# Seven stage borders of a two-layer cross-attention and feed-forward kernel, reordered in one change

## The chip, the cores and the metric

One core of a Trainium2 chip. The metric is the device time of one execution of the whole program in microseconds (us). TensorE is PE in the rows, VectorE DVE, ScalarE ACT, GpSimd POOL and SyncE, which only issues transfers here, SP.

## The reference, cut to what matters

Two batches of 256 tokens, width 512, and a context of two times 512 rows. Four blocks follow one another, each adding to `x`:

```python
x = x + fake_quant_matmul(layernorm(x), ctx)      # q = clip(round(v / s + z), 0, 255), (q - z) * s on both sides
x = x + ffn(layernorm(x))                         # NF4 weights: code[q] * absmax per 64, 512 -> 1792 -> 512, silu(g) * u
x = x + attention(layernorm(x), ctx)              # 32 heads over 8 key heads of 128; keys and values of ctx AND of the
                                                  # normalised x (768 rows); rms_norm of q and k; softmax; Wo
x = x + moe(layernorm(x))                         # shared expert 512 wide (4 units) + 16 experts of 128, top 2 of a softmax
```

## The kernel before

All 512 tokens sit on 128 partitions in four tiles (`TT` = 4), the width in four blocks of 128 (`KD` = 4). Each engine runs its own list of instructions in the order in which they are written, and semaphores are the only link between the lists. So the order written by hand decides which instruction stands behind which wait. Precision comes from splitting each operand in a high and a low float16 half ("hi" is a copy by ScalarE, line 429; "lo" a subtraction by VectorE) and multiplying three of the four pairs (`product`, line 723: three matmuls per block `k`).

- *Start.* SP issues x, the four quantisation scalars, then the context, the weights of values and keys and the first codes. VectorE computes seven small parameters `qp` (lines 1149 to 1157), then `layernorm`: four `bn_stats` (1092), four aggregations (1095), variance plus epsilon (1097), `rsqrt` (1066 to 1081), four normalised tiles (1104). ScalarE scales them (438), VectorE rounds them and splits context and weights, and TensorE begins.
- *`rsqrt`* makes an inverse root from a bit-trick seed and three Newton rounds, eleven small dependent operations. It serves every layer normalisation, the keys' root mean square (`key_rms`, one for each of 12 key tiles) and the queries' (`query_rms`, two for each group). Inside attention it is a generator: `advance` puts a few steps between the other instructions of a step, and what is left runs ahead of step 2.
- *Feed-forward.* 14 units of 128 inner columns, two to a `pair`, seven pairs. ScalarE evaluates six curves of the 4-bit codes for each unit (480), VectorE combines them in six terms of two halves each (1131, `combine_term`, d = 0 to 5). TensorE: gate and up of unit 2i (777), a key projection of the context (723), down of 2i (784), gate and up of 2i+1, key transposes (796), down of 2i+1. `activate` (1203) is VectorE's product of silu(gate) and up, which the down matmuls wait for; for unit 2i it stands behind term d = 3 of unit 2i+1. In pair 0 there are no keys yet, and values of the context are projected instead.
- *Third normalisation and own keys.* TensorE transposes the normalised tiles into four banks, ScalarE and VectorE split them block by block (`ln_lo`, line 1283), and TensorE waits for all four blocks before it projects keys, values and the first queries of the tokens (`project_keys`, `project_queries`).
- *Attention.* 8 key heads (`g`), 16 steps each (four query heads by four token tiles). A step: TensorE's score (936, 937), VectorE's row maximum (1345) and its negation (1354), ScalarE's exponential (656) and high copy, GpSimd's low half (423), a transposing transfer by SP (361). With fixed delays behind it come probabilities times values (`attend`), the split of that output (`out_hi`, `out_lo`, line 1364), the output projection, and VectorE's sum into `x_res` (`add_attention`, 1372). A score waits for the exponential two steps back. Between them TensorE projects the queries of the next group, whose weights VectorE splits in `wq_lo` (1291). Before the first score TensorE runs half the queries of group 1 (`next_queries(1, 0, range(2))`).
- *Tail of attention.* Steps 16 to 28 hold only the delayed work. At step 22 VectorE runs the whole normalisation of token tiles 0 and 1, and behind step 28 that of tiles 2 and 3. The split weights of the second expert (`expert_hi(1, 1)` at step 13 of the last group on ScalarE, `expert_lo(1, 1)` on VectorE ahead of step 16) are prepared here too; SP loads them behind the first transpose of the last group.
- *Experts.* 20 units. TensorE: gate and up of expert e (24 matmuls), output of e-1 (12 matmuls). VectorE for each: the product (1457), the low half of the weights of e+2 (1377), the low half of the product (1461), four sums of expert e-1 (1451). After expert 0 VectorE works the whole router (1469 to 1501) before it takes up expert 1.

## Time and profile before

| | us |
|---|---|
| median of 3 runs | 1020.98 (1018.81 to 1023.42) |
| the profiled execution | 1017.93 |
| its span | 1015.9 |
| TensorE busy | 918.7 (90%) |
| VectorE busy | 780.9 (77%) |
| ScalarE busy | 621.7 (61%) |
| GpSimd busy | 216.4 (21%) |
| mean granted clock of TensorE | 0.983 of full |

A share of busy time is a mean over stages with different limits. What TensorE's idle time is made of, and at which place in the program it lies, is in the view of waits and in the order of time.

### The profile page before, as it was taken

The numbers are of one execution on the slowest core, as the hardware profiler recorded it, in microseconds if no ns is written. First come the engines' busy times: TensorE is split into PE (matmuls) and PEld (weight loads), VectorE is DVE, ScalarE is ACT, GpSimd is POOL, SyncE is SP. The second block draws the span as 40 slices with busy tenths as digits, with TensorE's granted clock in tenths as the row PEclk, the third lists the DMA queues.
The fourth block names the chain that finished last, engine by engine and source line by source line (L and its number), as shares of the span: only waits on it lengthen the run. The fifth ranks groups of instructions, "written<-read, shape, count | busy, mean of one in ns | idle before, by whom it ended". The sixth has DMA issues, their size and how long they took to land.

```text
span 1015.9 us, 14316 instructions
## 1 busy us (share of the span) xinstructions
PE 918.7 (90%) x4248; PEld 448.2 (44%) x4248; DVE 780.9 (77%) x1441; ACT 621.7 (61%) x896; POOL 216.4 (21%) x145
## 2 busy tenths in 40 slices
PE   0798989999989978999999999999998867899998
PEld 0343433444345444454554545454454424344443
DVE  4899798988766455878778887878878775776776
ACT  3675897787446557777676676767566733333331
POOL 0000000000000005544444445454445520000000
PEclk9999999999999989999999999999999998999999
DMA  7522333323201008886767766776688860232201
GB/s 293 174 64 92 102 102 108 96 90 93 73 0 63 1 1 166 166 161 124 166 130 151 158 124 145 165 150 126 118 144 183 170 187 23 72 122 93 93 31 42
DMA packets 221588, 115.86 MB, mean 114 GB/s; under 512 B 203632, under 2 KB 203632, under 8 KB 221552
## 3 DMA queue, kind: packets, MB, share of 16 engines
q1 hardware_dynamic: 221552, 115.41, 47.5%
q8 instruction: 19, 0.31, 0.1%
q14 instruction: 17, 0.14, 0.0%
HBM read 64.01 MB, written 1.05 MB: 64 GB/s over the span
## 4 chain that ended last, share of the span: by engine, by line
issue 60%; POOL 19%; PE 15%; DVE 3%; ACT 1%; DMA 0%; POOLq 0%; SPq 0%; DVEq 0%; ACTq 0%
POOL arena L423 19%; PE psum L723 15%; ACT arena L429 1%; DMA arena<-wo 0%; DVE arena L1451 0%; DVE arena L1372 0%; POOLq L422 0%; DVE bn L1092 0%; DVE arena L1457 0%; SPq L361 0%; DVE arena L1377 0%; DVE arena L1495 0%; DVE arena L1104 0%; DVE arena L1461 0%; ACT arena L691 0%
## 5 line engine op out<-in xcount | busy, mean ns | idle before, releaser
L723 PE MATMUL psum<-arena 128*128 128x512 f16 x2640 | 604.4, 383 | 46.5 <-DVE arena L1364 8.6
L723 PEld LDWEIGHTS psum<-arena 128*128 128x128 f16 (+1 forms) x2640 | 255.2, 98 | 361.9 <-issue 58.9
L423 POOL TENSOR_TENSOR arena<-arena 128x768 f16<-128x768 f32 x128 | 214.9, 1679 | 605.7 <-ACT arena L429 605.7
L429 ACT ACTIVATE arena<-arena 128x768 f16<-128x768 f32 (+2 forms) x212 | 192.9, 925 | 88.5 <-DVE arena L1457 68.8
L656 ACT ACTIVATE arena<-psum,neg_max,rq_now 128x768 f32<-128x768 f32 x128 | 126.6, 989 | 115.4 <-DVE neg_max L1354 112.8
L1345 DVE TENSOR_REDUCE row_max<-psum 128x1 f32<-128x768 f32 x128 | 122.2, 954 | 69.9 <-PE psum L937 69.4
L1131 DVE SCALAR_TENSOR_TENSOR arena<-arena 128x768 f32<-128x768 f32 x168 | 148.9, 953 | 4.6 <-ACT arena L480 4.0
L936 PE MATMUL psum<-arena 128*128 (+1 forms) x384 | 133.0, 382 | 3.2 <-ACT arena L656 3.1
L480 ACT ACTIVATE arena<-arena,curve_b 128x1536 f32<-128x1536 int32 (+1 forms) x84 | 127.7, 1566 | 3.5 <-DVE arena L1131 2.7
L429 ACT ACTIVATE arena<-psum 128x512 f16<-128x512 f32 (+3 forms) x126 | 72.4, 586 | 89.4 <-PE psum L723 70.8
L777 PE MATMUL psum<-arena 128*128 128x512 f32 x224 | 105.8, 628 | 10.9 <-DVE arena L1131 10.9
L937 PE MATMUL psum<-arena 128*128 (+1 forms) x384 | 105.2, 274 | 0.0
L1372 DVE SCALAR_TENSOR_TENSOR arena<-psum,inv_sum,arena 128x512 f32<-128x512 f32 x128 | 95.5, 746 | 8.5 <-PE psum L723 6.1
L777 PEld LDWEIGHTS psum<-arena 128*128 128x128 f32 x224 | 44.3, 200 | 70.7 <-issue 53.3
L1377 DVE SCALAR_TENSOR_TENSOR arena<-arena 128x1536 f16<-128x1536 f32 x20 | 35.6, 1780 | 37.2 <-ACT arena L429 37.2
L936 PEld LDWEIGHTS psum<-arena 128*128 (+1 forms) x384 | 40.2, 105 | 47.2 <-ACT arena L656 5.0
L1451 DVE SCALAR_TENSOR_TENSOR arena<-psum,combine,arena 128x512 f32<-128x512 f32 x80 | 54.3, 744 | 0.0
L784 PE MATMUL psum<-arena 128*128 128x512 f32 x112 | 51.0, 598 | 2.4 <-DVE arena L1203 2.4
L937 PEld LDWEIGHTS psum<-arena 128*128 (+1 forms) x384 | 37.7, 98 | 14.4 <-issue 0.3
L877 PEld LDWEIGHTS psum<-ones,arena 128*128 128x128 f32 x256 | 35.0, 198 | 5.1 <-ACT arena L656 0.3
L784 PEld LDWEIGHTS psum<-arena 128*128 128x128 f32 x112 | 20.7, 190 | 25.3 <-issue 22.5
L877 PE MATMUL psum<-ones,arena 128*128 128x1 f32 x256 | 31.5, 244 | 0.0
(117 smaller groups left out, 557.2 us busy)
## 6 DMA issues: line engine op xcount, KB each, us to landing
arena<-experts SPq DMA_DIRECT2D x20, 768.0 KB, 4.3
arena<-codes SPq DMA_DIRECT2D x14, 768.0 KB, 6.3
arena<-absmax SPq DMA_DIRECT2D x28, 384.0 KB, 5.1
arena<-wq SPq DMA_DIRECT2D x8, 1024.0 KB, 6.0
arena<-wo SPq DMA_DIRECT2D x16, 512.0 KB, 4.6
arena<-ctx_t SPq DMA_DIRECT2D x1, 2048.0 KB, 12.3
arena<-wv SPq DMA_DIRECT2D x1, 2048.0 KB, 17.0
arena<-ctx SPq DMA_DIRECT2D x2, 1024.0 KB, 19.4
```

The costliest lines, as they stand in the source:

```text
L423: pool.tensor_tensor(lo, probs[n % 2], hi, ALU.subtract).then_inc(probs_split, 1)
L429: nc.scalar.activation(o, i, ACT.Copy, scale=scale).then_inc(done, 1)
L480: nc.scalar.activation(target[name], source[name], ACT.Abs if name == "bend" else ACT.Square, scale=CURVES[name][0], bias=curve_b[:, f:f + ...
L656: nc.scalar.activation(probs[n % 2], SCORE[n % 2], ACT.Exp, scale=rq_now[:, h * TT + s:h * TT + s + 1], bias=neg_max[:, n % 4:n % 4 + 1], ...
L723: m = nc.tensor.matmul(o, lhs(a, k), rhs(b, k), start=first and n == 0, stop=last and n == total - 1)
L777: m = nc.tensor.matmul(o, w0[b][:, c + k * P:c + (k + 1) * P], xnT32[:, k, :], start=k == 0, stop=k == KD - 1)
L784: m = nc.tensor.matmul(DOWN[t], h0[b][:, t * P:(t + 1) * P], w0[b][:, 2 * D:3 * D], start=first, stop=True, skip_group_check=True)
L936: nc.tensor.matmul(o[:, 0:CTX], q, key_head(KTc[kb], g, b * CTX, CTX), start=p == 0, stop=p == parts - 1)
L937: m = nc.tensor.matmul(o[:, CTX:KEYS], q, key_head(KTl[kb], g, b * (KEYS - CTX), KEYS - CTX), start=p == 0, stop=p == parts - 1)
L1131: vec.scalar_tensor_tensor(o[:, r], in0[:, r], scalar, in1[:, r], op0, op1).then_inc(terms_combined, 1)
L1345: m = step.did(vec.tensor_reduce(row_max[:, c], SCORE[n % 2], AX, ALU.max))
L1372: vec.scalar_tensor_tensor(x_res[:, s, :], PROJ[h % 2], inv_sum[:, c:c + 1], x_res[:, s, :], ALU.mult, ALU.add)\
```

## The change

Nine edits, in the order of the program:

1. The seven quantisation parameters move into `layernorm`, between the statistics and the variance sum (`middle=quant_params`).
2. `rsqrt` has nine operations instead of eleven: other constants, a Newton round, then one step of third order.
3. In a pair's first half `activate` stands behind term 4 instead of term 3.
4. The first key projection of the own rows waits for the split of each block `k` by itself.
5. `next_queries(1, 0, ...)` on TensorE and both `wq_lo(1, ...)` on VectorE move behind the first score and its negated maximum.
6. The second expert's load moves from the first to the last step of the last group, its high half behind ScalarE's last `out_hi`, its low half behind `ln_lo`.
7. The last normalisation is a generator: tiles 0 and 1 run three operations a step from step 21 on, and the first statistics of tile 2 ahead of step 28's sum.
8. For expert 1 the low half of the product and the sums of expert 0 come ahead of the low half of expert 3's weights.
9. VectorE takes up expert 1 in the middle of the router, behind the eight maxima and their indices.

```diff
@@ first transfers and ScalarE @@
                     if n == 0 and last:
                         sp.wait_ge(q_projected, KVH * GROUP)
                         load_expert(0, 0)
+                    if n == STEPS - 1 and last:
                         load_expert(1, 1)
...
-                    if n in (7, 13) and not has_q:
-                        expert_hi(n // 8, n // 8)
+                    if n == 7 and not has_q:
+                        expert_hi(0, 0)
...
                 if S is not None:
                     out_hi(S, (n - OUT) // GROUP)
-
+            expert_hi(1, 1)
@@ TensorE @@
-            pe.wait_ge(ln_hi, 2 + KD)
-            pe.wait_ge(ln_ready, 2 + KD)
+            def normed(k):
+                pe.wait_ge(ln_hi, 2 + k + 1)
+                pe.wait_ge(ln_ready, 2 + k + 1)
...
-                project_keys(z, own_rows(t))
+                if t == 0:
+                    project_keys(z, own_rows(t), wait_for=normed)
+                else:
+                    project_keys(z, own_rows(t))
...
-            next_queries(1, 0, range(2))
...
                     outputs(g, n, first)
+                    if first and n == 0:
+                        next_queries(1, 0, range(2))
@@ VectorE: rsqrt @@
-                for r in range(3):
+                for scale in (-RSQRT_A, RSQRT_S):
...
-                    n = step.did(vec.scalar_tensor_tensor(t, y, -0.5, y, ALU.mult, ALU.mult))
+                    n = step.did(vec.scalar_tensor_tensor(t, y, scale, y, ALU.mult, ALU.mult))
...
-                    if r < 2:
-                        n = step.did(vec.scalar_tensor_tensor(y, t, 1.5, y, ALU.add, ALU.mult))
-                vec.scalar_tensor_tensor(y, t, 1.5, y, ALU.add, ALU.mult).then_inc(done, 1)
+                    if scale < 0:
+                        n = step.did(vec.scalar_tensor_tensor(y, t, RSQRT_B, y, ALU.add, ALU.mult))
+                    else:
+                        n = step.did(vec.scalar_tensor_tensor(t, t, -1.25 / RSQRT_S, t, ALU.add, ALU.mult))
+                yield
+                step.wait(n)
+                vec.scalar_tensor_tensor(y, t, 1.875, y, ALU.add, ALU.mult).then_inc(done, 1)
@@ VectorE: layernorm becomes layernorm_steps, a generator with a yield behind each operation @@
+                middle()
                 step.wait(last)
                 n = step.did(vec.tensor_scalar(ln_v[:, c], mv[:, c, 1], LN_EPS, None, ALU.add))
...
+            def layernorm(tiles=range(TT), to=xn, middle=lambda: None):
+                run(layernorm_steps(tiles, to, middle))
...
             dve.wait_ge(x_loaded, 16)
-            layernorm()
+            layernorm(middle=quant_params)
@@ VectorE: pair @@
-                    if d == 3:
+                    if d == 4:
                         activate(2 * i, 0)
@@ VectorE: attention @@
-            wq_lo(1, 0)
-            wq_lo(1, 1)
...
                     negate_maximum(n, m)
+                    if first and n == 0:
+                        wq_lo(1, 0)
+                        wq_lo(1, 1)
@@ VectorE: tail @@
-            expert_lo(1, 1)
+            front, back = layernorm_steps(range(2), xn_last), layernorm_steps(range(2, TT), xn_last)
             for n in range(STEPS, LAST):
                 outputs(KVH - 1, n)
-                if n == STEPS + 6:
+                if n == STEPS + 4:
                     dve.wait_ge(attn_added, STEPS * KVH - 2 * GROUP)
-                    layernorm(range(2), xn_last)
+                if n > STEPS + 4:
+                    for _ in range(3):
+                        next(front, None)
+                if n == LAST - 2:
+                    run(front)
+                    dve.wait_ge(attn_added, STEPS * KVH - GROUP)
+                    next(back)
             dve.wait_ge(attn_added, STEPS * KVH)
-            layernorm(range(2, TT), xn_last)
+            run(back)
             ln_lo(2 + KD, LN_BANK2)
+            expert_lo(1, 1)
@@ VectorE: experts @@
+                def halves():
+                    dve.wait_ge(e_h_hi, e + 1)
+                    vec.tensor_tensor(e_hT[c % 2][1], e_h[c % 2], e_hT[c % 2][0], ALU.subtract).then_inc(e_h_split, 1)
+                    if add:
+                        add_expert(e - 1, lambda t: combine[:, t, bass.ds(e - 1, 1)])
+
+                early = isinstance(e, int) and e == 1
+                if early:
+                    halves()
                 if split:
                     expert_lo(e + 2, (c + 2) % 4)
...
                 n = step.did(vec.max_index(top8i[:, t, :], top8[:, t, :], rprob[:, t, :]))
+            dve.wait_ge(consts_ready, 3)
+            expert(1, 1)
...
-            expert(1, 1)
```

## Rows read from the trace of the kernel before

**Rows 1.** TensorE's waits over the whole span: in total, how often, the longest (us).

```profile
PE psum L723 <- issue: 7.3, 6, 3.6
...
PE psum L723 <- DVE arena L1372: 6.4, 5, 2.2
PE psum L713 <- DVE arena L1104: 5.6, 2, 5.2
```

**Rows 2.** Transfers issued up to 60 us; last column: us to landing.

```profile
arena<-wv SPq DMA_DIRECT2D x1, 2048.0 KB, 17.0
...
arena<-x SPq DMA_DIRECT2D x1, 1024.0 KB, 5.9
```

**Rows 3.** Order of time at the start (start us, duration us), VectorE.

```profile
10.47 0.16 DVE L1149 RECIPROCAL qp<-quant_in 128x1 f32<-128x1 f32 x1 [10.47 <-DMA quant_in<-quant]
...
11.17 2.46 DVE L1092 BATCH_NORM_STATS2 bn<-arena 128x6 f32<-128x512 f32 x4
...
13.95 0.17 DVE L1097 TENSOR_SCALAR ln_v<-mv 128x4 f32<-128x4 f32 x1
14.15 0.17 DVE L1066 TENSOR_SCALAR ln_t<-ln_v 128x4 int32<-128x4 int32 x1
```

**Rows 4.** Order of time in pair 0, VectorE and TensorE.

```profile
78.96 7.04 DVE L1131 SCALAR_TENSOR_TENSOR arena<-arena 128x768 f32<-128x768 f32 x8
...
86.74 3.67 PE L784 MATMUL psum<-arena 128*128 128x512 f32 x8 [1.98 <-DVE arena L1203]
91.31 7.13 PE L777 MATMUL psum<-arena 128*128 128x512 f32 x16 [0.91 <-DVE arena L1131]
```

**Rows 5.** Order of time in the loop of pairs, VectorE and TensorE.

```profile
176.13 0.69 DVE L1203 SCALAR_TENSOR_TENSOR arena<-psum,arena 128x512 f32<-128x512 f32 x1 [1.84 <-PE psum L777]
...
191.61 0.69 DVE L1203 SCALAR_TENSOR_TENSOR arena<-psum,arena 128x512 f32<-128x512 f32 x1 [0.70 <-PE psum L777]
...
198.14 8.83 PE L777 MATMUL psum<-arena 128*128 128x512 f32 x16 [2.09 <-DVE arena L1131]
```

**Rows 6.** Order of time at the third normalisation, ScalarE, VectorE and TensorE.

```profile
300.90 2.04 ACT L429 ACTIVATE arena<-psum 128x512 f16<-128x512 f32 x4
...
302.02 2.48 DVE L1283 TENSOR_TENSOR arena<-psum,arena 128x512 f16<-128x512 f32 x4
...
304.60 7.03 PE L723 MATMUL psum<-arena 128*128 128x512 f16 x24 [3.59 <-issue]
```

**Rows 7.** Order of time ahead of the first score, TensorE and VectorE.

```profile
369.20 2.05 PE L723 MATMUL psum<-arena 128*128 128x512 f16 x6 [3.21 <-DVE arena L1291]
...
367.82 2.36 DVE L1291 SCALAR_TENSOR_TENSOR arena<-arena 128x1024 f16<-128x1024 f32 x2
...
374.73 0.96 DVE L1345 TENSOR_REDUCE row_max<-psum 128x1 f32<-128x768 f32 x1 [4.46 <-PE psum L937]
```

**Rows 8.** Order of time at one root step of the last group.

```profile
775.75 1.55 DVE L1073 SCALAR_TENSOR_TENSOR rq_t<-rq_next 128x8 f32<-128x8 f32 x1
...
775.63 1.64 POOL L423 TENSOR_TENSOR arena<-arena 128x768 f16<-128x768 f32 x1 [0.73 <-ACT arena L429]
```

**Rows 9.** Order of time in the tail of attention, ScalarE and TensorE.

```profile
813.74 2.20 ACT L429 ACTIVATE arena<-arena 128x1536 f16<-128x1536 f32 x2
...
831.95 0.60 ACT L429 ACTIVATE arena<-psum 128x512 f16<-128x512 f32 x1 [6.88 <-PE psum L723]
...
837.59 4.40 PE L723 MATMUL psum<-arena 128*128 128x512 f16 x12 [4.38 <-DVE arena L1364]
...
848.02 1.97 PE L713 MATMUL psum<-ident,arena 128*128 128x128 f32 x8 [5.16 <-DVE arena L1104]
```

**Rows 10.** Order of time at the first experts, TensorE and VectorE.

```profile
873.56 8.62 PE L723 MATMUL psum<-arena 128*128 128x512 f16 x39 [3.38 <-DVE arena L1451]
...
870.48 1.76 DVE L1377 SCALAR_TENSOR_TENSOR arena<-arena 128x1536 f16<-128x1536 f32 x1 [2.07 <-ACT arena L429]
...
875.39 0.68 DVE L1457 SCALAR_TENSOR_TENSOR arena<-psum,arena 128x512 f32<-128x512 f32 x1
```

More of the change, by code:

```diff
@@ L34 @@
 ROUND = 12582912.0
-RSQRT_SEED = 1597463007.0
+RSQRT_SEED = 1597299968.0
+RSQRT_A, RSQRT_B = 0.5188419818878174, 1.519423484802246
+RSQRT_S = (3.0 / 8.0) ** 0.5
 NF4_LEAD = 0.04431173950433731
@@ L786, in down, with project_keys @@
                 m.then_inc(down_done, 1)
-            def project_keys(z, src, banks=(KV0, KV1)):
+            def project_keys(z, src, banks=(KV0, KV1), wait_for=lambda k: None):
                 for h in range(2):
-                    product(banks[h], src, lambda b, k: w_k[b][:, k, h * 512:(h + 1) * 512], range(KD), k_projected)
+                    product(banks[h], src, lambda b, k: w_k[b][:, k, h * 512:(h + 1) * 512], range(KD), k_projected,
+                            wait_for=wait_for if h == 0 else lambda k: None)
             def transpose_keys(z, banks, buf=0):
@@ L1087, in _, with layernorm_steps @@
             ln_rstd = 0
-            def layernorm(tiles=range(TT), to=xn):
+            def layernorm_steps(tiles, to, middle=lambda: None):
                 c = slice(tiles[0], tiles[-1] + 1)
-                n = [step.did(vec.bn_stats(bn[:, t, :], x_res[:, t, :])) for t in tiles]
+                n = []
+                for t in tiles:
+                    n.append(step.did(vec.bn_stats(bn[:, t, :], x_res[:, t, :])))
+                    yield
                 for t in tiles:
@@ L1095, in layernorm @@
                     last = step.did(vec.bn_aggr(mv[:, t, :], bn[:, t, :]))
+                    yield
+                middle()
                 step.wait(last)
                 n = step.did(vec.tensor_scalar(ln_v[:, c], mv[:, c, 1], LN_EPS, None, ALU.add))
+                yield
                 step.wait(n)
-                run(rsqrt(ln_r[:, c], ln_v[:, c], ln_t[:, c], ln_rstd_ready))
+                yield from rsqrt(ln_r[:, c], ln_v[:, c], ln_t[:, c], ln_rstd_ready)
+                yield
                 nonlocal ln_rstd
@@ L1146, in ctx_values_lo, with quant_params @@
                 values_lo(z, ctx_values(0, z), ctx_values(1, z), VALUE_BANKS[z])
-            dve.wait_ge(quant_loaded, 64)
-            step.did(vec.reciprocal(qp[:, 0:1], quant_in[:, 0:1]))
-            step.did(vec.reciprocal(qp[:, 1:2], quant_in[:, 2:3]))
-            step.did(vec.tensor_scalar(qp[:, 2:3], quant_in[:, 1:2], -1.0, 128.0, ALU.mult, ALU.add))
-            step.did(vec.tensor_scalar(qp[:, 3:4], quant_in[:, 3:4], -1.0, 128.0, ALU.mult, ALU.add))
-            step.did(vec.tensor_tensor(qp[:, 4:5], quant_in[:, 0:1], quant_in[:, 2:3], ALU.mult))
-            step.wait()
-            n = step.did(vec.tensor_tensor(qp[:, 6:7], qp[:, 2:3], qp[:, 3:4], ALU.mult))
-            step.wait(n)
-            vec.tensor_scalar(qp[:, 5:6], qp[:, 6:7], float(D), None, ALU.mult).then_inc(quant_ready, 1)
+            def quant_params():
+                dve.wait_ge(quant_loaded, 64)
+                step.did(vec.reciprocal(qp[:, 0:1], quant_in[:, 0:1]))
+                step.did(vec.reciprocal(qp[:, 1:2], quant_in[:, 2:3]))
+                step.did(vec.tensor_scalar(qp[:, 2:3], quant_in[:, 1:2], -1.0, 128.0, ALU.mult, ALU.add))
+                step.did(vec.tensor_scalar(qp[:, 3:4], quant_in[:, 3:4], -1.0, 128.0, ALU.mult, ALU.add))
+                step.did(vec.tensor_tensor(qp[:, 4:5], quant_in[:, 0:1], quant_in[:, 2:3], ALU.mult))
+                step.wait()
+                n = step.did(vec.tensor_tensor(qp[:, 6:7], qp[:, 2:3], qp[:, 3:4], ALU.mult))
+                step.wait(n)
+                vec.tensor_scalar(qp[:, 5:6], qp[:, 6:7], float(D), None, ALU.mult).then_inc(quant_ready, 1)
             dve.wait_ge(x_loaded, 16)
-            layernorm()
+            layernorm(middle=quant_params)
             def quantise(o, v, done):
@@ L1457, in expert @@
                 vec.scalar_tensor_tensor(e_h[c % 2], bank[5 + 2 * (c % 2)], INV, e_gate[c % 2], ALU.mult, ALU.mult).then_inc(e_h_ready, 1)
+                def halves():
[6 more added lines that the diff above has]
+                    halves()
                 if split:
                     expert_lo(e + 2, (c + 2) % 4)
-                dve.wait_ge(e_h_hi, e + 1)
-                vec.tensor_tensor(e_hT[c % 2][1], e_h[c % 2], e_hT[c % 2][0], ALU.subtract).then_inc(e_h_split, 1)
-                if add:
-                    add_expert(e - 1, lambda t: combine[:, t, bass.ds(e - 1, 1)])
+                if not early:
+                    halves()
             expert(0, 0, add=False)
```

6 lines of the change are left out of this document (3 added, 3 removed).

## The prediction

> **What bounds the kernel now.** I read the waits of TensorE first, because TensorE is the engine that has work nearly everywhere, and only time in which it stands still can be won back without taking work away. The view lists few large waits, and none is spread over the loops: most sit where one stage hands over to the next [rows 1]. Then I read the order of time around each of these places, TensorE's rows beside VectorE's and ScalarE's, to see what ends the wait last. The bracket behind a row is the idle time before it and what ended it; a row without one follows its predecessor at once. TensorE's clock is at one of two levels, and a row of matmuls shows which: 16 fp32 matmuls take 7.13 us at 2.4 GHz [rows 4] and 8.83 us where part of them ran at 1.2 GHz [rows 5].
>
> All terms below are against the profiled execution: 1017.93 us, of which the span is 1015.9 and 2.03 lie around it. The median of the three runs is 1020.98, which is 3.05 above it.
>
> **The parts, one by one.**
>
> *Start.* VectorE's first instruction waits for the four quantisation scalars until 10.47, works seven small ones, and starts the statistics at 11.17; the sum of variance and epsilon comes at 13.95 [rows 3]. The activations lie in the same queue ahead of the scalars and land 5.9 us after their issue, the first of all, so by about 7 us. With the parameters put behind the statistics, these run from 7 to 10 under the wait, and the variance sum comes at about 11.2: 2.75 saved. Each root loses two dependent small operations; one such step takes 0.20 (13.95 to 14.15), so 0.40 per root. Together 3.15. What could take its place is the weight load: issued in the first microseconds, it lands 17.0 later [rows 2], about when ScalarE would now want it, near 20.6. I take 3.15, bounds 1.5 (that load late by as much as it is early now) and 3.3. The next normalisation has TensorE waiting for it too, in the smaller of the two waits of line 713 (5.6 in all, 5.2 the longest, [rows 1]), so 0.4 more: 3.55.
>
> *Activation of the gate one term later, in the first half of a pair.* In the loop VectorE waits 1.84 for TensorE at this place [rows 5]; one term earlier fills it. But the next place where it waits for TensorE, the second activation, already has 0.70 of slack and only gets more, and from there on nothing changes: one term, two key halves, one term, and TensorE starts the next gate after 2.09. So the loop period stays, and I cost its gain at nothing. The delayed activation is hidden by the key projection, which stands between gate and down; without that cover it would cost one term, 1.76 (a quarter of the 7.04 of eight, [rows 4]). Pair 0 has no such cover: there the down matmuls wait 1.98 for this very activation, until 86.74. They would start at 88.5 and end, after their 3.67, at 92.2, where the next gate now starts at 91.31: a loss of 0.9. The idle time before them grows to 3.74. After an idle 3.59 elsewhere, 24 matmuls took 7.03 [rows 6], where at the full clock they take about 5.3 (39 in 8.62, [rows 10]): 1.7 for the lower clock. Part of it would lie in the idle time; I take 1.4. Pair 0 costs 2.3, bounds 0.5 and 2.6. In pair 1 the shorter root is on the path once, 0.4 back. Net loss 1.9.
>
> The Trainium skill's page TensorE: Matmul & The Clock Gate (Part 1) says the lower clock is the default and activity releases it; by that rule too, a longer stall in pair 0 is paid twice. The trace agrees, by the 7.03.
>
> *Third normalisation, waits per block.* TensorE waits for all four pieces until 304.60; ScalarE has copied the first from 300.90, and VectorE subtracts from 302.02, four in 2.48 [rows 6]. Two roots ahead of it are shorter, 0.8, but ScalarE's first copy ends near 301.5, so the first piece is ready at 302.1; later pieces come every 0.62, and three matmuls take 0.65. TensorE starts 2.45 earlier, and with only 1.2 idle the lower clock (1.7) goes too: 4.15. Bounds 2.0 and 4.5. Afterwards TensorE works without a break until 366, where the wait of [rows 7] begins, so nothing takes it back.
>
> *First score ahead of the next queries.* TensorE waits 3.21 for the split of the second query weights, which VectorE does from 367.82 in two of together 2.36; only then come the last squares and the score, and VectorE's first maximum starts at 374.73 [rows 7]. The score needs only the keys' split, done at 367.8, so it starts 1.3 earlier and skips the 2.05 of the query matmuls. But the first half of the weight split (1.2) now stands behind the maximum (0.96) and its negation (0.2), TensorE waits about 2.4 for it, and the second score stands behind nine query matmuls. The second exponential, on which the fourth score waits, comes 0.3 to 3 earlier, by the clock TensorE has after these gaps. I take 1.5, bounds a loss of 1 and a gain of 3.
>
> The Trainium skill's page SBUF — State Buffer (Who interferes with whom) speaks against this move: a VectorE instruction with two SBUF inputs and a GpSimd one that reads SBUF exclude each other for a whole instruction. A small root step took 1.55 beside GpSimd's 1.64 [rows 8]. If the moved split met it, this term would fall to about nothing; but GpSimd's first subtraction needs an exponential and a copy of ScalarE first, and by then the split is about done.
>
> *Roots inside attention.* Here the price of a step is not 0.20 alone: one that meets GpSimd takes 1.5 [rows 8]. The steps that are left over run at the third score of a group and delay the output sums, for which TensorE waits five times, 6.4 in all [rows 1]. Two steps less at each: five times 0.4, so 2.0. Bounds 0 (if the next wait takes it) and 6.4 (all those waits gone).
>
> *Second expert's load, high and low half moved back.* ScalarE's two copies of 2.20 at 813.74 are one of the probabilities and this expert's; without the latter everything in the last steps comes about 1.3 earlier [rows 9]. The low half moves from VectorE's tail to where it is hidden by the first expert's 24 matmuls (5.3 against its 1.76). The load leaves the place where the transposes of the last group begin; TensorE's waits without releaser are 7.3 in all, of which 3.6 are the third normalisation's [rows 1], so at most 3.7 is to be had. I take 0.5, bounds 0 and 1.5, since most of it recurs in other stages.
>
> *Last normalisation spread.* TensorE's last output projection waits 4.38 for a split that stands behind half the normalisation [rows 9]. ScalarE's piece of it is ready at 832.55, so 831.25 with the 1.3; behind one sum (0.75) and the split itself the matmuls start at 832.8 instead of 837.59: 4.8. The root's steps now stand between the last sums, three a step: 1.5 lost. Behind the last sum one statistics instruction (0.64) and two root steps fall away: 1.0 won. The transposes then start near 843.7 instead of 848.02: 4.3 with the 1.3, bounds 2.5 and 6.
>
> *Experts.* TensorE waits 3.38 for the first sum of expert 0, behind the whole router [rows 10]. With expert 1 and this sum pulled into the router, that wait goes. But the rest of the router still precedes expert 2: VectorE reaches it at 874.3 instead of 875.39, since only one wait of 2.07 for ScalarE's copy goes and short ones of about 1.0 come. From there to the first sum that TensorE needs it is 5.9 (the product and two more of about 0.7, the wait of 2.07, the split of 1.76), so TensorE goes on at 880.2. Before, it would have come there at 881.4 (873.56 and 36 matmuls of 0.22), so it waits about 2 one expert later than now. Gain 1.2, bounds 0 and 3.4.
>
> **Sum.** 3.55 − 1.9 + 4.15 + 1.5 + 2.0 + 0.5 + 4.3 + 1.2 = 15.3. 1017.93 − 15.3 = 1002.6; set on the median, 1005.7.
>
> **The rivals.**
> - *Handed back.* ScalarE's and VectorE's chains set the pace behind every border: first score, roots and load give nothing, the tail 2.5, the third normalisation 2.0, the start 1.5 less. Gain: 2.05 − 1.9 + 2.0 + 2.5 + 1.2 = 5.9, time 1015. For it: the new waits of 2.4 and 2.1 that I found behind two of the borders. Against: the long unbroken run after the third normalisation.
> - *The clock comes with it.* In the loop a gate starts after 2.09 idle and takes 8.83 [rows 5], and three more do the same, where 7.13 is the time at the full clock; in pair 0 an idle 1.98 was without effect [rows 4]. If the shifted starts keep the clock up, 1.7 × 4 = 6.8 more: 999.
> - *Slower: the activation stalls every pair.* If the down matmuls waited for it in all seven pairs as in pair 0, the price is 7 × (1.76 + 1.7) = 24.2, with 17.6 of gains elsewhere: 1028. It decides the sign from 2.5 per pair. Against it: in the loop VectorE waits for TensorE at this point, not the reverse [rows 5].
> - *Nothing arrives.* The borders trade one wait for another throughout: 1019, within 0.5%.
>
> **How the numbers follow.** Forecast 0.60; clock 0.13; handed back 0.18; nothing arrives 0.06; slower 0.03. A measurement of this kernel tells about 0.5% (5 us) from no change. Faster means under 1015.9: forecast, clock and five sixths of handed back, 0.88. Same: 0.09. Slower: 0.03. The range reaches from the clock's case to handed back: 998 to 1015.
>
> **What would show it.** The variance sum of line 1097 near 11.2, not 13.95. In pair 0 a wait of about 3.7 ahead of the down matmuls; in the loop the same period, with TensorE's 2.09, and VectorE's idle time moved to the second activation. No wait over 1.3 at the third normalisation. VectorE's first maximum 3 to 5 us nearer to the end of the key splits, and a new wait of TensorE for the weight split. The idle 4.38 of the tail under 1.2. A wait of about 2 ahead of expert 2's output matmuls. The prediction is wrong if the loop's period moves, or if the time behind a border is handed back before the next.

## The result: 996.0 us, below the range that was given

The kernel after takes 996.04 us (median of four runs, 994.60 to 996.91), the kernel before, run beside it, 1020.74 (1018.81 to 1023.42). The ratio is 0.9755, with a 95% interval of 0.973 to 0.978: 2.4% faster. Forecast were 1005.7 and a range of 998 to 1015. The sign was right, the size was not: the time lies 2 us under the lower end. The profiled execution of after took 994.60, 992.7 of it the span, 23.2 less than the span of before.

**Where the time came from.** The same row of TensorE is looked up in both traces, border by border; the first column of differences shows by how much it starts earlier, the second what the stage behind the last border added, the third the terms of the prediction.

| up to | before | after | earlier by | gained in it | forecast |
|---|---|---|---|---|---|
| first gate matmuls | 72.55 | 68.53 | 4.02 | 4.02 | 3.55 |
| transposes of the third norm | 299.10 | 295.26 | 3.84 | −0.18 | −1.9 |
| squares of the own keys | 351.22 | 343.44 | 7.78 | 3.94 | 4.15 |
| squares of group 1 | 423.65 | 413.42 | 10.23 | 2.45 | 1.5 |
| last scores, row with idle 1.63 | 806.06 | 787.69 | 18.37 | 8.14 | 2.5 |
| transposes of the last norm | 848.02 | 824.72 | 23.30 | 4.93 | 4.3 |
| end of the span | 1015.9 | 992.7 | 23.2 | −0.1 | 1.2 |

Six terms are near theirs, or off by less than 2. One is not: the groups of attention gave 8.14 where 2.0 for the roots and 0.5 for the load stood.

TensorE's waits after (total, times, longest), which answer to [rows 1]:

```profile
PE psum L780 <- DVE arena L1156: 10.0, 5, 2.1
...
PE psum L726 <- DVE arena L1318: 5.9, 7, 2.7
PE psum L787 <- DVE arena L1230: 4.8, 3, 3.7
PE psum L716 <- DVE arena L1125: 4.6, 1, 4.6
...
PE psum L726 <- DVE arena L1397: 3.7, 6, 1.8
PE psum L726 <- issue: 3.5, 4, 1.6
```

The 3.6 of the third norm is no longer among the waits on issue, and the waits for the output sums (L1397, L1372 before) fell from 6.4 to 3.7. The low half of the query weights (L1318) is waited for 5.9 in all, about as much as before (L1291: 5.6, the longest 3.2); its longest is now the 2.7 behind the first score. L1230 is the activation, and its 3.7 is the new wait of pair 0. The first line, five waits of 2.1 in the loop over pairs, is as it was.

The borders, in order of time (start, duration, engine, line; in brackets the idle time before and what ended it). VectorE at the start, the rows of [rows 3]:

```profile
10.54 0.16 DVE L1175 RECIPROCAL qp<-quant_in 128x1 f32<-128x1 f32 x1 [1.75 <-DMA quant_in<-quant]
...
11.24 0.16 DVE L1116 TENSOR_SCALAR ln_v<-mv 128x4 f32<-128x4 f32 x1
```

The scalars still arrive at 10.5, but the statistics are done by then, and the variance sum comes at 11.24 instead of 13.95. TensorE in pair 0, at the third norm, at the first score and in the tail, for [rows 4], [rows 6], [rows 7] and [rows 9]:

```profile
84.46 3.67 PE L787 MATMUL psum<-arena 128*128 128x512 f32 x8 [3.72 <-DVE arena L1230]
...
194.29 8.83 PE L780 MATMUL psum<-arena 128*128 128x512 f32 x16 [2.09 <-DVE arena L1156]
...
298.51 5.34 PE L726 MATMUL psum<-arena 128*128 128x512 f16 x24 [1.34 <-DVE arena L1310]
...
360.05 1.02 PE L883 MATMUL psum<-ones,arena 128*128 128x1 f32 x8 [1.85 <-DVE arena L1245]
360.93 0.38 PE L944 MATMUL psum<-arena 128*128 128x512 f16 x1
...
364.73 1.86 PE L726 MATMUL psum<-arena 128*128 128x512 f16 x4 [2.66 <-DVE arena L1318]
...
814.60 0.81 PE L726 MATMUL psum<-arena 128*128 128x512 f16 x3 [0.84 <-DVE arena L1389]
...
824.72 1.97 PE L716 MATMUL psum<-ident,arena 128*128 128x128 f32 x8 [4.63 <-DVE arena L1125]
...
858.17 2.14 PE L726 MATMUL psum<-arena 128*128 128x512 f16 x9 [2.48 <-DVE arena L1486]
```

At the third norm the 3.59 became 1.34, and the 24 matmuls take 5.34, not 7.03. The loop's row is the one of [rows 5], unchanged. The tail's 4.38 became 0.84, and the experts' wait moved one expert on and fell from 3.38 to 2.48 ([rows 10]).

**Inside attention.** The place that decided it, step 10 of a group, before and after. Before, VectorE and GpSimd:

```profile
571.50 0.96 DVE L1345 TENSOR_REDUCE row_max<-psum 128x1 f32<-128x768 f32 x1 [0.84 <-PE psum L937]
572.37 0.76 DVE L1073 SCALAR_TENSOR_TENSOR rq_t<-rq_next 128x8 f32<-128x8 f32 x1
573.06 0.20 DVE L1354 TENSOR_SCALAR neg_max<-row_max,rq_now 128x1 f32<-128x1 f32 x1
...
575.06 0.96 DVE L1345 TENSOR_REDUCE row_max<-psum 128x1 f32<-128x768 f32 x1 [0.45 <-PE psum L937]
575.94 1.05 DVE L1081 SCALAR_TENSOR_TENSOR rq_next<-rq_t,rq_next 128x8 f32<-128x8 f32 x1
576.91 0.20 DVE L1354 TENSOR_SCALAR neg_max<-row_max,rq_now 128x1 f32<-128x1 f32 x1
...
571.47 1.64 POOL L423 TENSOR_TENSOR arena<-arena 128x768 f16<-128x768 f32 x1 [2.35 <-ACT arena L429]
575.33 1.64 POOL L423 TENSOR_TENSOR arena<-arena 128x768 f16<-128x768 f32 x1 [2.21 <-ACT arena L429]
```

After:

```profile
561.60 0.16 DVE L1095 SCALAR_TENSOR_TENSOR rq_next<-rq_t,rq_next 128x8 f32<-128x8 f32 x1
562.40 0.96 DVE L1370 TENSOR_REDUCE row_max<-psum 128x1 f32<-128x768 f32 x1 [0.65 <-PE psum L945]
563.40 0.21 DVE L1379 TENSOR_SCALAR neg_max<-row_max,rq_now 128x1 f32<-128x1 f32 x1
...
562.67 1.65 POOL L426 TENSOR_TENSOR arena<-arena 128x768 f16<-128x768 f32 x1 [2.21 <-ACT arena L432]
```

Before, the eleventh step of the root (L1081) stands in step 10 between the row maximum and its negation, on which the exponential waits. GpSimd's split of the last probabilities runs from 575.33 to 576.97. The root step begins in it and ends at 576.99: it takes 1.05 for its 0.17. The step a turn earlier, 572.37 to 573.13, ends likewise with the split that ends at 573.11. After, the root is through at 561.76, ahead of step 10, and the negation follows its maximum at once. At step 2 it is another thing. The second root's last steps and the copy of its result (L1319) run ahead of that score's row maximum, though nothing holds them:

```profile
547.38 0.16 DVE L1073 SCALAR_TENSOR_TENSOR rq_t<-rq_next 128x8 f32<-128x8 f32 x1
...
547.77 0.17 DVE L1081 SCALAR_TENSOR_TENSOR rq_next<-rq_t,rq_next 128x8 f32<-128x8 f32 x1
547.97 0.17 DVE L1319 TENSOR_SCALAR rq_now<-rq_next 128x8 f32<-128x8 f32 x1
548.07 0.96 DVE L1345 TENSOR_REDUCE row_max<-psum 128x1 f32<-128x768 f32 x1
```

The three steps and the copy take 0.7 there. After, one step and the copy are left, and the maximum still follows them without a wait, in all eight groups:

```profile
534.94 0.16 DVE L1095 SCALAR_TENSOR_TENSOR rq_next<-rq_t,rq_next 128x8 f32<-128x8 f32 x1
535.13 0.17 DVE L1346 TENSOR_SCALAR rq_now<-rq_next 128x8 f32<-128x8 f32 x1
535.23 0.96 DVE L1370 TENSOR_REDUCE row_max<-psum 128x1 f32<-128x768 f32 x1
```

The change did not clear every place of this kind. In steps 0, 1 and 9 of a group one root step stands between the maximum and its negation as before, and meets a split in six or seven of the eight groups of after; step 1 is the dearest (1.40 to 1.65 in six groups):

```profile
531.30 0.96 DVE L1370 TENSOR_REDUCE row_max<-psum 128x1 f32<-128x768 f32 x1
532.17 1.58 DVE L1083 SCALAR_TENSOR_TENSOR rq_t<-rq_next 128x8 f32<-128x8 f32 x1
533.68 0.20 DVE L1379 TENSOR_SCALAR neg_max<-row_max,rq_now 128x1 f32<-128x1 f32 x1
...
532.10 1.64 POOL L426 TENSOR_TENSOR arena<-arena 128x768 f16<-128x768 f32 x1 [2.37 <-ACT arena L432]
```

What moving these steps behind the negation would give was not tested.

### The profile page after: what moved, and what is told of

It is laid out like the page before. It is cut to its first block, busy times and chain, and to the rows that moved or that the text cites. A ratio compares the mean times of both kernels' runs of the same rounds, so it can differ in the third digit from the quotient of the medians.

```text
span 992.7 us, 14225 instructions
## 1 busy us (share of the span) xinstructions
PE 912.3 (92%) x4248; PEld 447.4 (45%) x4248; DVE 763.0 (77%) x1375; ACT 619.7 (62%) x896; POOL 213.2 (21%) x145
## 3 DMA queue, kind: packets, MB, share of 16 engines
HBM read 64.01 MB, written 1.05 MB: 66 GB/s over the span
## 4 chain that ended last, share of the span: by engine, by line
PE 69%; DVE 14%; ACT 6%; issue 5%; DMA 3%; SPq 1%; DVEq 0%; ACTq 0%
PE psum L726 48%; PE psum L780 7%; PE psum L944 6%; PE psum L945 3%; DVE arena L1156 3%; PE psum L787 2%; PE psum L883 2%; DVE row_max L1370 2%; ACT arena L483 2%; ACT arena L432 1%; DMA arena<-wo 1%; SPq L363 1%; ACT arena L509 1%; DVE arena L1397 1%; DVE arena L1162 1%
## 5 line engine op out<-in xcount | busy, mean ns | idle before, releaser
L426 POOL TENSOR_TENSOR arena<-arena 128x768 f16<-128x768 f32 x128 | 211.7, 1654 | 588.5 <-ACT arena L432 588.5
L1397 DVE SCALAR_TENSOR_TENSOR arena<-psum,inv_sum,arena 128x512 f32<-128x512 f32 x128 | 95.5, 746 | 9.2 <-PE psum L726 6.2
```

Of the source, the lines that this page charges most:

```text
L426: pool.tensor_tensor(lo, probs[n % 2], hi, ALU.subtract).then_inc(probs_split, 1)
L1397: vec.scalar_tensor_tensor(x_res[:, s, :], PROJ[h % 2], inv_sum[:, c:c + 1], x_res[:, s, :], ALU.mult, ALU.add)\
```

## The experiments

Two stretches are read in nearly every run: **attention**, from TensorE's first squares of group 1 to its row with the idle 1.63 (before 382.41, after 374.27), and pair 0. Ratios are to runs of the kernel before in the same series.

**Count or place.** Theory A: the two steps that fall at step 2 and step 10 cost a turn of GpSimd each, and place decides. Theory B, the prediction's: a step is worth its own 0.2. Three kernels tell them apart.

The short root alone, in the kernel before:

```
-                for r in range(3):
+                for scale in (-RSQRT_A, RSQRT_S):
...
-            PER_GROUP = STEPS + 2 + 2 * 10
+            PER_GROUP = STEPS + 2 + 2 * 8
```

> The kernel before with the nine-step inverse root alone. Theory A, that inside attention the two dropped steps are worth a turn of GpSimd each (the eleventh step stood between a row maximum and its negation at step 10, the last ones ahead of step 2): the stretch from the second group's start to the attend of the last tile (424.5 to 806.1 in the kernel before) shortens by 7 to 8 us, and the start, pair 1 and the third normalisation give 0.4 + 0.4 + 0.4 + 0.8, so 9 to 10 us in all, a time near 1011. Theory B, that the steps are worth only their own 0.2 us as in the prediction, and the rest of the attention gain came from the moved first score and the moved load: 4 us in all, a time near 1016.5.

Measured: 1008.94, ratio 0.988 [0.981, 0.995], so about 12 less where Theory A had 9 to 10, with an interval from 5 to 19; attention 373.41, 9.0 less.

The long root put back into the kernel after (the reverse of that diff):

> The changed kernel with the eleven-step inverse root put back, all else kept. Theory A: 9 to 10 us slower than the changed kernel, near 1005.5, with the waits of 0.7 for line 1389 and 0.9 for the sums back in each group. Theory B: 4 us slower, near 1000.

Measured: 1008.13, ratio 0.9854 [0.9799, 0.9909], 12.1 above the 996.04 of after, more than either theory said; attention 382.30, all of the gain gone, and the waits of 0.66 and 0.86 to 2.19 are back.

The kernel before, its root uncut, but one step more behind the negation, so that none is left for step 2 or step 10:

```
                     negate_maximum(n, m)
-                    advance(2)
+                    advance(3)
```

> The kernel before with all eleven root steps, but three instead of two of them issued right behind the negated maximum, so that none is left for step 2 or step 10 of a group. If it is the place of the last steps that costs (theory A), attention shortens by 5 to 8 us and the time is near 1014. If it is their number (each step 0.2 us of VectorE), nothing changes: 1020.5.

Measured: 1007.64, ratio 0.9871 [0.9818, 0.9923]; attention 372.69, 9.7 less, with all eleven steps. Place alone gives what the short root gave, so Theory B falls. (In step 1 another root step stands there in this kernel and still meets a split, 1.43 for 1.61.)

**Which place.** `advance(3 if n >= 8 else 2)` and `advance(3 if n < 8 else 2)` in the same line.

> The kernel before, with eleven-step roots; only in the second half of each attention group three root steps instead of two follow the negation of the row maximum, so that the last root step no longer falls to step 10. Theory A (each of the two late root steps makes the attention wait, and place decides): about half of the 9.7 that moving both gave, 4 to 6 between the start of group 1 and the last attention row, and the negation of step 10 no longer has an instruction ahead of it. Theory A2 (only one of the two places costs): either all of the 9 or nothing here, and the reverse in the companion kernel. Theory B (an instruction less on the path is worth its own 0.2): no more than 1 here.

> The companion: only in the first half of each attention group three root steps follow the negation, so that the last root step no longer falls to step 2. Theory A: 4 to 6 in the same stretch, and this and its companion add up to the 9.7 of both. Theory A2: all or nothing, the reverse of its companion. Theory B: no more than 1.

Measured: 1017.09, ratio 0.9937 [0.9899, 0.9976], attention 375.99, 6.4 less; and 1018.02, ratio 0.9941 [0.9919, 0.9964], attention 378.63, 3.8 less. Together 10.2 against the 9.7 of both at once: both places cost, though of the steps that were moved away by the rows only the one of step 10 met a split. "A turn of GpSimd each" is shown for that one alone, and why step 2 is worth 3.8 stays open. With step 10 clean, the copy at the head of the groups (L1319) no longer meets a split either: 168 ns on the mean of the eight between 425 and 640, where before and placed_step2 show 530 and 581. In the second kernel step 10 still reads as before:

```profile
573.69 0.96 DVE L1345 TENSOR_REDUCE row_max<-psum 128x1 f32<-128x768 f32 x1 [0.46 <-PE psum L937]
574.57 1.05 DVE L1081 SCALAR_TENSOR_TENSOR rq_next<-rq_t,rq_next 128x8 f32<-128x8 f32 x1
575.55 0.20 DVE L1354 TENSOR_SCALAR neg_max<-row_max,rq_now 128x1 f32<-128x1 f32 x1
```

In the first it is clean:

```profile
577.51 0.16 DVE L1081 SCALAR_TENSOR_TENSOR rq_next<-rq_t,rq_next 128x8 f32<-128x8 f32 x1
578.12 0.96 DVE L1345 TENSOR_REDUCE row_max<-psum 128x1 f32<-128x768 f32 x1 [0.46 <-PE psum L937]
579.12 0.21 DVE L1354 TENSOR_SCALAR neg_max<-row_max,rq_now 128x1 f32<-128x1 f32 x1
```

**Why such a step is dear.** One instruction that nobody needs is put back at this place of the kernel after, in two forms:

```
                     advance()
+                    if n == 10:
+                        vec.scalar_tensor_tensor(pad_out[:, 0:8], pad_in[:, 0:8], 1.5, pad_in[:, 0:8], ALU.add, ALU.mult)
                     negate_maximum(n, m)
```

> The kernel after with one instruction added per attention group, in step 10 between the row maximum and its negation: a scalar_tensor_tensor of 128x8 numbers, both operands from small tiles, its result read by nobody. It leaves nothing out. Theory C (what makes a late root step dear is GpSimd: VectorE's small operation on two operands of SBUF ends only when GpSimd's 1.64 split of the same step ends, and its own 0.17 becomes about 1.05): the added row takes 0.9 to 1.1 in the groups, from group 1 to the last attention row 376 to 380 instead of 373.4, the median 3 to 6 up. Theory B (an instruction costs its own 0.2): 1 to 1.2 over six groups, within 0.2%.

The other form is `vec.tensor_scalar(pad_out[:, 0:8], pad_in[:, 0:8], 1.5, 1.0, ALU.mult, ALU.add)`.

> The same instruction slot, but a tensor_scalar of 128x8 with one operand. Theory C in the narrow form (only operations with two operands of SBUF wait for GpSimd, since the negation itself, a tensor_scalar, takes 0.21 beside it): the row takes 0.17 and the stretch stays within 1.5 of 373.4. Theory C in the wide form (every small operation waits, the negation only by chance not): as the two-operand kernel.

Measured: 1003.85, ratio 0.9842 [0.9804, 0.988], attention 380.01; and 1003.90, ratio 0.9845 [0.9808, 0.9883], attention 381.54. Eight instructions, which take 0.16 each where no split runs, made the kernel some 8 us slower, of which the traces show 5.7 and 7.3 in attention; the rest lies ahead of group 1, in part in pair 0, whose clock fell in both traces. The one with one operand, and GpSimd beside it:

```profile
565.49 0.96 DVE L1373 TENSOR_REDUCE row_max<-psum 128x1 f32<-128x768 f32 x1 [0.66 <-PE psum L947]
566.37 1.06 DVE L1440 TENSOR_SCALAR pad_out<-pad_in 128x8 f32<-128x8 f32 x1
567.34 0.20 DVE L1382 TENSOR_SCALAR neg_max<-row_max,rq_now 128x1 f32<-128x1 f32 x1
...
565.75 1.65 POOL L428 TENSOR_TENSOR arena<-arena 128x768 f16<-128x768 f32 x1 [2.21 <-ACT arena L434]
```

It ends at 567.43, GpSimd's row at 567.40. This is no single case. In the trace of before (360 to 860), 31 operations of 128x8 with all operands in SBUF start inside a split with at least 0.2 of it left; all 31 end 0.01 to 0.04 behind it, and none that starts elsewhere takes over 0.3. In the trace of after it is 25 of 25. So the narrow form of Theory C (only two operands wait) falls, and GpSimd as the cause stands in the wide form, though not for every operation: the negation, a tensor_scalar of 128x1, takes 0.21 in the middle of a split (563.40 above). The Trainium skill, page SBUF — State Buffer (Who interferes with whom), says that besides two SBUF inputs it is VectorE's two-port modes that lock GpSimd out and are locked out by it, and that a tensor_scalar can enter them; the 1.06 agrees. The size of a late step is then its whole 1.05 on the chain from maximum to exponential, 0.88 of it through GpSimd. It is met in six groups (1 to 6), 6.2 together, beside 6.4 for clearing step 10 in the kernel before, and 7.3 for adding this form, 5.7 for the other.

**The other borders, undone one by one in the kernel after.**

The quantisation parameters ahead of the activations and the one wait for the third norm:

```
+            quant_params()
             dve.wait_ge(x_loaded, 16)
-            layernorm(middle=quant_params)
+            layernorm()
...
                 if t == 0:
-                    project_keys(z, own_rows(t), wait_for=normed)
-                else:
-                    project_keys(z, own_rows(t))
+                    normed(KD - 1)
+                project_keys(z, own_rows(t))
```

> The kernel after, with two early edits put back: the quantisation parameters ahead of the wait for the activations, and one wait for all six blocks of the third norm ahead of the projection of the own keys. Theory A (both waits lay on TensorE's path, as the shifts of the two traces showed): the first gate row 3.8 later, the own keys a further 2 to 3 later (PE's wait of 1.34 becomes 3.6) and a stretch of low clock back in them; the median 6 to 7 up. Theory B (the third norm's delay is refilled, since TensorE waits again at the first score): the start's 3.8 alone reaches group 1.

Measured: 1003.04, ratio 0.9823 [0.9765, 0.9882], 7.0 above the 996.04 of after. The first gate starts at 72.39, and from the third norm's transposes to the own keys' squares it takes 51.65 (after 48.18, before 52.12), with a wait of 3.12. Together that is 7.3 in the trace, about the 7.0 of the median: both delays reach the end, Theory A. (That the delay of pair 0 differs between the two traces as well, 22.4 against 19.4, is the matter of after_act3 below.)

The first score's order:

```
                 pe.wait_ge(done, 2 * (CT + TT))
+            next_queries(1, 0, range(2))
...
                     outputs(g, n, first)
-                    if first and n == 0:
-                        next_queries(1, 0, range(2))
```

> The kernel after, with the order at the first score put back: the queries of group 1 for the first two heads ahead of the first score, and their two low halves of the query weights ahead of the first row maximum. Theory A (the order is worth what the shifts of the two traces showed): group 1 starts 2.4 later than in the kernel after, PE waits 3.2 ahead of the queries, a second stretch of low clock returns about 14 behind the first; the median is 2.5 up. Theory B (the gain was the clock's and not the order's, since the attention refills a short delay): group 1 starts within 0.5 of the kernel after.

Measured: 1000.29, ratio 0.9758 [0.9719, 0.9796]. From the own keys to group 1 it takes 117.41 instead of 114.91, 2.5 more, and the second stretch of low clock is back at 378.00 to 381.75. The trace bears out Theory A; the ratio, equal to that of after, can't resolve 2.5 us here.

The last norm in one piece, with the load and both halves of expert 1 where they were:

```
-                if n == STEPS + 4:
+                if n == STEPS + 6:
                     dve.wait_ge(attn_added, STEPS * KVH - 2 * GROUP)
-                if n > STEPS + 4:
-                    for _ in range(3):
-                        next(front, None)
+                    layernorm(range(2), xn_last)
...
```

> The kernel after, with the last layernorm put back in one piece behind the outputs, the second half of it after the last addition, and the load and both halves of expert weight 1 at their places of before. Theory A (the spread norm and the later halves are worth 4.9 to the transposes of the last norm): from the last attention row to those transposes 42 instead of 37 (before: 41.96, after: 37.03), with the waits of 3.0, 4.4 and 5.2 back. Theory B (part of the gain was the roots' count, nine steps instead of eleven in each norm): no more than 41.

Measured: 1001.80, ratio 0.9818 [0.9761, 0.9875], 5.8 above after. The tail takes 40.98 (after 37.03, before 41.96): 3.95 is the spreading's and the halves'. The 0.98 that is left fits the shorter roots, as Theory B allowed: after_old_root takes 37.80 there, 0.8 more than after. The other 2 of the 5.8 are not the tail's; this trace is 2.5 behind that of after ahead of it, in stages that the edit does not touch. Attention takes 373.81 with the load at its old place (after 374.27), so moving the load gave nothing there.

The activation one term later, undone:

```
-                    if d == 4:
+                    if d == 3:
                         activate(2 * i, 0)
```

> The changed kernel with the gate activation back behind term 3 in the first half of a pair. If the later activation only costs in pair 0 (gate of unit 1 comes 0.46 later there by the two traces), the time falls by 0.5 to 1, 995.3, with the loop period the same. If the clock loss of the prediction exists in some runs, by up to 2. If the later activation helps somewhere in the pairs, the kernel is slower by 0.5 or more.

Measured: 992.99, ratio 0.9722 [0.967, 0.9774], not told apart from 0.9755 by itself. Pair 0 tells more. In the eight kernels run here whose activation stands behind the third term, the gate of unit 1 starts 19.4 behind that of unit 0, with 1.98 idle and down matmuls of 5.37. In the eight where it stands behind the fourth, with 3.72 idle, it starts 22.2 to 22.4 behind it six times, with down matmuls of 6.4 to 6.7; once 20.9 and once 19.4. So the later activation mostly costs 3.0. The traces of before and after, 18.76 and 19.44, kept the full clock there.

**Towards a better kernel.** TensorE's 2.09 in each pair of the loop ends when VectorE has done the last term, which stands behind two low halves of the keys. In the second half of a pair they change places (with the activation back behind the third term):

```
-                    if d == 4:
+                    if d == (5 if with_keys else 4):
                         if with_keys:
                             keys_lo(i - 1, ctx_keys(0, i - 1), ctx_keys(1, i - 1), (KV0, KV1))
```

> A try at a kernel that beats both: the kernel after, with the first activation back behind the third term, and in the loop over pairs the low halves of the keys one term later, so that the last term of the pair does not wait behind them. Theory A (PE's wait of 2.09 ahead of the next pair's gates and the low clock that follows each, 1.7 a pair, both come from the last term being late): the loop's period falls from 30.95 to 27.5 to 29, some 10 to 15 over the five pairs, median near 982. Theory B (the wait is handed to the keys' transposes, which then wait for their low halves): the period stays within 0.5 of 30.95 and a wait of about 2 stands ahead of the keys' transposes.

Measured: 978.64, ratio 0.9561 [0.9534, 0.9588]. The period falls from 30.95 to 27.42, and no gate of the loop waits:

```profile
160.81 7.07 PE L780 MATMUL psum<-arena 128*128 128x512 f32 x16
167.72 5.34 PE L726 MATMUL psum<-arena 128*128 128x512 f16 x24
172.90 3.60 PE L787 MATMUL psum<-arena 128*128 128x512 f32 x8
176.33 7.03 PE L780 MATMUL psum<-arena 128*128 128x512 f32 x16
183.20 1.04 PE L800 MATMUL psum<-ident,arena 128*128 128x128 f32 x8
184.69 3.70 PE L787 MATMUL psum<-arena 128*128 128x512 f32 x8 [0.45 <-DVE arena L1230]
```

Both gates follow at once and take their 7.03 and 7.07. The same move alone in the kernel before:

> The kernel before with the one move that the change does not make: in the second half of a pair the low halves of the keys one term later, behind the last term. Theory A (the last term's lateness is all of TensorE's 2.09 a pair, whatever else is there): the loop's period falls from 30.8 to 27.5, the own keys start 14 to 17 earlier, the median 1004 to 1008. Theory B (it needs the shorter roots of the kernel after): the period stays over 29.

Measured: 1005.18, ratio 0.9859 [0.9819, 0.9899]; the own keys start at 291.87 instead of 304.60, 12.7 earlier (13.7 counted from the first gate, 1.0 later in this run). It needs nothing of the change.

The low halves of group 1's query weights back ahead of the first row maximum, with TensorE's new order kept:

```
             keys_lo(z, key_tile(0, z), key_tile(1, z), KEY_BANKS[TT + 1])
+            wq_lo(1, 0)
+            wq_lo(1, 1)
...
                     negate_maximum(n, m)
-                    if first and n == 0:
-                        wq_lo(1, 0)
-                        wq_lo(1, 1)
```

> The kernel after, with VectorE's two low halves of group 1's query weights ahead of the first row maximum again, where VectorE stands idle for 2.1, and TensorE's order as after (score, then the queries). Theory A (TensorE's wait of 2.66 ahead of the queries is for these halves and makes the low clock of 362 to 369): the wait falls under 0.5, the stretch of low clock there is gone or halved, group 1 starts 3 to 5 earlier, the median 3 to 5 down. Theory B (the wait is handed to the first probabilities, which come 0.4 later): less than 1.

Measured: 993.19, ratio 0.9745 [0.9684, 0.9806]. TensorE's wait of 2.66 is gone, and from the own keys to group 1 it takes 111.63, 3.3 less. The ratio does not settle whether that reaches the end.

The two together, with the late activation in pair 0 only, and then with no late activation:

> A try at a better kernel: the last term ahead of the key halves in the loop over pairs, the query weights' low halves ahead of the first row maximum, and the first activation behind the fourth term in pair 0 and behind the third in the others. If the parts add: 978.6 less 3 to 5 at the first score and 1.4 in pair 0, so 972 to 975. If the clock takes its stretch elsewhere: 977 to 980.

> The try at a better kernel in its third form: key halves behind the last term, query weights' low halves ahead of the first row maximum, every first activation behind the third term. If the two parts add: 978.6 less 3, so 975 to 977. If the clock gives one of its stretches back elsewhere: 978 to 981.

Measured: 982.76, ratio 0.9616 [0.9556, 0.9676], and 977.85, ratio 0.9582 [0.9542, 0.9621]. The 3.3 did not add: from the own keys to group 1 it takes 115.36 and 114.81, as in keys_last (115.14), with low-clock stretches at 357.75 to 368.25 and 356.25 to 363.50. The best kernels, keys_last and keys_wq, equal within their intervals, beat both: 4.2 to 4.4% under before, and 17 to 18 us under the median of after.

## Why the prediction was wrong

**The failed step** is "Roots inside attention": "Two steps less at each: five times 0.4, so 2.0. Bounds 0 and 6.4." The runs gave 8.1 for the stretch, and 9.7 for placement alone. The prediction had the row that prices it, a root step of 1.55 beside GpSimd's 1.64 [rows 8], and even said that a leftover step delays the output sums. It then multiplied by the 0.20 of an undisturbed step and counted steps rather than places. Listing which root step falls into which score of a group, and which of them stands between a maximum and its negation, would have shown that two fewer steps take the one out of step 10, between a maximum and its negation, and leave one instead of three, beside the copy, ahead of the maximum of step 2. The upper bound failed too: it took the sum of TensorE's waits for the output sums. But a chain through score, maximum, exponential and split costs more than those waits show: waits of L1364 (2.0 between 425 and 640) went with it, and the period of a middle group fell by 1.68, from 57.73 to 56.05 (over the whole stretch it is 8.14 for seven groups, 1.2 each).

**Start** (3.55, measured 4.02) and **third norm** (4.15, measured 3.94; 3.47 undone): right in mechanism and size, the row of 11.24 and the wait of 1.34 as forecast. The first gate starts at 69.37 on the mean of the ten traces with both the new start and the short root, and at 73.14 on that of the five with neither: 3.8.

**Pair 0** (−2.3): the mechanism was right, a wait of 3.7 and later the low clock. The two traces show −0.7, since neither lost clock there; six of eight other kernels with this edit show −3.0 against those without it, more than the bound of 2.6. The loop's period stayed, as forecast.

**First score** (1.5, measured 2.45): the new wait of 2.4 is there as 2.66. The 0.95 more fits the low clock, which no run takes apart from the order: before, it was granted in 369.75 to 376.75 and 383.5 to 387, after only in 362.25 to 369.25. That GpSimd would hardly meet the moved split was right: its first row starts at 365.54, and the split ends at 365.73.

**Load** (0.5): attention did not change when it was undone together with the tail (373.81 against 374.27), so nothing of it lies there; its part in the tail is not isolated.

**Last norm** (4.3, measured 4.93) had the right steps. **Experts** (1.2, measured −0.1): the wait moved one expert on and came out at 2.48 for the forecast 2, and the low clock of 823 to 830.25, behind the last norm's wait, made the 24 matmuls there take 6.86, where before they took 5.81.

**The setting on the median**: 3.05 lay between the profiled run and the median of before; after, it is 1.4. Of the 9.7 us by which the forecast missed the median, 1.6 are this, and 8.0 the sum of terms (15.3 for the 23.3 between the two profiled executions), of which attention is 5.6, counting 2.0 and 0.5 against its 8.1.

**The rivals.** "The clock comes with it" came nearer, 999, but not by its mechanism: the loop has as many stretches of low clock as before, four. "The activation stalls every pair" did not happen.

## What to carry to other kernels

- When a small instruction is slipped between two instructions of a chain, price it by the engine that may hold VectorE at that place, not by its duration elsewhere, and write down which step falls into which slot: a length that does not fill the slots evenly puts its remainder somewhere.
- Bound a saving inside a loop by the loop's period, not by the waits of one line.
- Look at the waits that come in every turn before the single borders: one line moved in the loop over pairs gave 14 to 17 us (keys_last against after_act3, and against after; 16 in the kernel before), where the nine edits together gave 25.

## What the runs showed of the hardware

- A VectorE operation of 128x8 numbers in SBUF that begins during a GpSimd tensor_tensor ends with it (1.05 and 1.06 against 0.16; 31 of 31 in the trace of before), with one operand as with two; one of 128x1 does not (0.21), and the operations with an operand in PSUM keep their time beside it (0.75 at 563.72 in the trace of after, where the mean of all 128 is 746 ns).
- The lower clock does not follow the length of a wait alone. After the 2.09 of the loop the gate took 8.83 in four pairs of the loop in before and after, but in only two of them in after_act3 (low clock at 193.5 to 197.25 and 255 to 258.5); after 1.98 in pair 0 the down matmuls took 3.67 in the trace of before and 5.37 in eight others; after 3.72 they took 3.67 in after and one other, 6.4 to 6.7 in six and 5.10 in one; after 3.6 at the third norm 24 matmuls took 7.03 in before and 5.34 in keys_last_only. So a single trace can be off by 1.7 to 3 us at one border, and a term of clock should be given as a range.
